# Stacks of q and k filled to 128 rows with zeros in the 16-head attentions

**Trace summary.** How to read it: one execution, slowest core, us unless ns; L and a number is a source line. 1 busy time by engine, 2 the same in 40 slices (tenths; PEclk the granted TensorE clock), 3 DMA queues, 4 the chain that set the end, 5 groups by cost and what they waited for, 6 DMA issues and landing times.

```text
span 3805.9 us, 54433 instructions
## 1 busy us (share of the span) xinstructions
PE 3228.6 (85%) x19392; PEld 1874.0 (49%) x19392; DVE 2567.9 (67%) x6180; ACT 2223.5 (58%) x4842; POOL 1497.1 (39%) x1308
## 2 busy tenths in 40 slices
PE   3767789999999999999998877887888898889876
PEld 1234446765654554445554433654457565544332
DVE  3887976566778867667787898777744555466432
ACT  2445544543766666667666655774666575767532
POOL 1554655343544634233573465545303311112000
PEclk9898999999999999999999999999999898999765
DMA  5122213321200011110100101334324343332210
GB/s 206 45 80 63 79 55 94 97 65 49 77 25 1 1 30 37 49 43 14 48 1 14 31 28 53 94 98 120 95 62 147 108 107 95 82 76 53 52 25 4
DMA packets 193607, 238.39 MB, mean 63 GB/s; under 512 B 36984, under 2 KB 154168, under 8 KB 191288
## 3 DMA queue, kind: packets, MB, share of 16 engines
q1 hardware_dynamic: 169016, 157.43, 14.6%
q0 software_dynamic: 24320, 77.47, 6.7%
HBM read 183.61 MB, written 53.74 MB: 62 GB/s over the span
## 4 chain that ended last, share of the span: by engine, by line
PE 49%; DVE 22%; ACT 11%; issue 8%; POOL 6%; DMA 2%; SPq 1%; DVEq 0%; ACTq 0%; POOLq 0%
PE psum L309 45%; DVE scratch L360 8%; ACT scratch L349 7%; PE psum L325 4%; DVE scratch L372 4%; DVE scratch L380 3%; POOL slots_in L427 2%; POOL scratch L360 2%; ACT L345 2%; DVE scratch L364 2%; POOL scratch L427 2%; ACT L349 2%; DVE scratch L368 1%; DVE scratch L376 1%; SPq L440 1%
## 5 line engine op out<-in xcount | busy, mean ns | idle before, releaser
L349 ACT ACTIVATE scratch<-psum 128x512 f32<-128x512 f32 (+8 forms) x1812 | 841.8, 494 | 848.0 <-PE psum L309 682.5
L309 PE MATMUL psum<-scratch 128*128 128x128 f32 (+15 forms) x8016 | 949.4, 324 | 132.5 <-ACT scratch L349 27.8
L360 POOL TENSOR_TENSOR scratch<-scratch 128x512 f32<-128x512 f32 (+3 forms) x536 | 686.0, 1292 | 820.7 <-DVE scratch L388 307.1
L349 ACT ACTIVATE scratch<-scratch 128x255 f32<-128x255 f32 (+8 forms) x1368 | 619.1, 479 | 476.9 <-DVE scratch L372 242.2
L309 PEld LDWEIGHTS psum<-scratch 128*32 128x32 f32 (+8 forms) x8016 | 593.5, 147 | 521.5 <-issue 216.2
L309 PE MATMUL psum<-scratch,w_constants 128*128 128x512 f32 (+2 forms) x848 | 431.8, 601 | 26.7 <-ACT scratch L349 19.7
L372 DVE TENSOR_TENSOR_SCAN scratch<-scratch 128x512 f32<-128x512 f32 x256 | 414.1, 1618 | 41.6 <-POOL scratch L360 41.6
L360 DVE TENSOR_TENSOR scratch<-scratch,psum 128x512 f32<-128x512 f32 (+2 forms) x532 | 309.4, 586 | 135.3 <-PE psum L309 106.6
L325 PE MATMUL psum<-w_constants,scratch 128*128 128x128 f32 (+2 forms) x1880 | 321.0, 291 | 57.6 <-DVE scratch L360 20.8
L380 DVE TENSOR_REDUCE scratch<-psum 128x2 f32<-128x512 f32 (+2 forms) x336 | 226.0, 677 | 211.5 <-PE psum L309 210.3
L309 PE MATMUL psum<-scratch,w_early 128*128 128x256 f32 (+10 forms) x912 | 300.8, 467 | 71.2 <-DVE scratch L360 43.1
(11 more groups left out here) (106 smaller groups left out, 4275.8 us busy)
## 6 DMA issues: line engine op xcount, KB each, us to landing
scratch<-b_out SPq DMA_DIRECT2D x80, 384.0 KB
slots_out<-scratch SPq DMA_DIRECT2D x112, 128.0 KB, 2.3
q_stack<-scratch SPq DMA_DIRECT2D x72, 192.0 KB, 2.7
scratch<-q_out SPq DMA_DIRECT2D x96, 96.0 KB
scratch<-slots_in SPq DMA_DIRECT2D x16, 512.0 KB
q_out<-scratch SPq DMA_DIRECT2D x40, 192.0 KB, 3.0
scratch<-slots_in SPq DMA_DIRECT2D x16, 448.0 KB
scratch<-q_stack SPq DMA_DIRECT2D x24, 288.0 KB
```

Source lines behind the costliest of these rows:

```text
L309: return self.engine.matmul(out, lhsT, rhs, start=start, stop=stop, **kw)
L349: return self.engine.activation(out, src, function, **kw)
L360: return self.engine.tensor_tensor(out, a, b, op)
```

**Old kernel.**

| | before |
|---|---|
| median of 3 runs | 3800.19 us (3792.7 to 3804.58) |
| the profiled execution | 3807.24 us, its span 3805.9 us |
| TensorE busy (PE) | 3228.6 us, 85% |
| VectorE busy (DVE) | 2567.9 us, 67% |
| ScalarE busy (ACT) | 2223.5 us, 58% |
| GpSimd busy (POOL) | 1497.1 us, 39% |
| chain that ended last | PE 49%, DVE 22%, ACT 11% |
| fillers, 128x512 bf16 | 1040, 331.4 us |

**Task.**

```python
B, S, D = x.shape
H, Dh = (16, 8)
q = (x @ Wq + bq).reshape(B, S, H, Dh)
latent = x @ Wl + bl
k = (latent @ Wk + bk).reshape(B, S, H, Dh)
v = (latent @ Wv + bv).reshape(B, S, H, Dh)
scores = jnp.einsum('bihd,bjhd->bhij', q, k) * SCALE
attn = jax.nn.softmax(scores, axis=-1)
out = jnp.einsum('bhij,bjhd->bihd', attn, v).reshape(B, S, D)
return out @ Wo + bo
```

**Modification.** The maxima's rows move to rows 125 to 127, and the rows between the stack and them (53, or 45 in the masked attention) are filled with zeros by two DMAs for each of a stream's two slots. Scores' products then run over 128 rows, the maxima's over 125. The third 16-head block has its own layout and keeps its rows. Fillers also change: they begin and end a group of their own, unless the bank is marked as `OPEN`, where they add zeros as before; the first kind of expert block no longer lists a free bank while it waits for its gelu.

```diff
@@ -250,6 +250,7 @@
 LATENCY, DMA_LATENCY, LOAD_LATENCY = 80, 2500, 20000
 PATIENCE = 500
+OPEN = "open"
 SCRATCH = 6384
@@ -316,9 +317,9 @@
             self.at = max(self.at, self.free)
         return self.used[int(self.free / self.SPAN)] < self.WANTED * self.SPAN
-    def keep_clock(self, bank, some, zeros):
-
-        self.matmul(bank, some, zeros, start=False, stop=False, skip_group_check=True)
+    def keep_clock(self, bank, some, zeros, is_open):
+
+        self.matmul(bank, some, zeros, start=not is_open, stop=not is_open, skip_group_check=True)
     def transpose(self, out, src, ident):
         self.spend(out, src, 130, 2)
@@ -506,15 +507,18 @@
     def keep_clock(self, until, going):
+
         e = self.engines["pe"]
         until -= (until - e.free) * self.LEFT
         for p in going:
             for bank, *read in p.free_banks if p.engine == "pe" else ():
+                is_open = bool(read) and read[0] is OPEN
+                read = read[is_open:]
                 if all(k in self.value and self.value[k][2] <= e.free for k in read):
                     while e.free + e.keep_time() < until and e.needed():
                         for k in read:
                             e.wait_ge(*self.value[k][:2])
-                        e.keep_clock(bank, *self.keep)
+                        e.keep_clock(bank, *self.keep, is_open)
     def step(self, p, going):
         self.now = p.engine
@@ -924,7 +928,7 @@
             e.matmul(self.b[:, 0:P], self.state if chunk else w["state0"], self.q[:, here], skip_group_check=True)
             for g in range(4):
                 rows = slice(32 * g, 32 * g + 32)
-                open_b = self.b, self["masked", t - 1, 3] if t else self["token", "v_tok"]
+                open_b = self.b, OPEN, self["masked", t - 1, 3] if t else self["token", "v_tok"]
                 e.wait_ge(*(yield self["one_head", t, g], None, open_b))
                 if g:
                     e.wait_ge(*(yield self["masked", t, g - 1]))
@@ -1269,7 +1273,7 @@
             step, j = divmod(i, self.IN_STEP)
             if j == 0 and step:
                 e.wait_ge(*(yield self["o", self.last_of(step - 1)]))
-            e.wait_ge(*(yield self["gelu", i], None, (self.b, self["token", "blocks", 3])))
+            e.wait_ge(*(yield self["gelu", i]))
             w2, at = self.weights(self.ORDER[i])[:, self.w2], self.out_at(i)
             for t in range(n):
                 last = e.matmul(self.b[:, at:at + P], self.h[i % 2][:, t * P:(t + 1) * P], w2[:, t * P:(t + 1) * P], start=(t == 0), stop=(t == n - 1))
@@ -1576,8 +1580,8 @@
     def lay_out(self):
         H = self.HALF
-        self.max_row = self.STACK + (8 if self.masked else 0)
-        self.rows = self.max_row + 3
+        self.filled = self.STACK + (8 if self.masked else 0)
+        self.max_row, self.rows = P - 3, P
         n = TILES * HEADS8 * (HD8 + 1)
         self.xn, self.v_wide = self.take(COLS), self.take(n + 32 - HD8 - 1)
         self.v = self.v_wide[:, 0:n].rearrange("p (t h c) -> p t h c", h=HEADS8, c=HD8 + 1)
@@ -1669,7 +1673,7 @@
         last.then_inc(*self.post("scores", u, i))
     def pe_maxima(self, e, u, i):
-        n, a = self.STACK + (8 if self.masked else 0), v2(self.a, TOKENS)
+        n, a = self.max_row, v2(self.a, TOKENS)
         if u:
             e.wait_ge(*(yield self["exp", u - 1, i], None, (self.b, *self.b_read.values())))
         elif i:
@@ -1877,6 +1881,10 @@
             for i, before in enumerate(self.freed_by if slot else ()):
                 for j in range(N_STREAMS):
                     e.wait_ge(*(yield self.core.parts[j][before]["x_out"]))
+            for name, rows in (("q_zeros", self.q_rows), ("k_zeros", self.k_rows)):
+                zeros = self.core.no_tokens.bitcast(BF16)[0:P - 3 - self.filled]
+                e.dma_start(rows[slot][self.filled:P - 3], over(zeros.unsqueeze(1), [P - 3 - self.filled, self.HALF, TOKENS])).then_inc(
+                    *self.post_dma("rows", slot, name))
             shape = [3, self.HALF, TOKENS]
             e.dma_start(self.k_rows[slot][m], over(self.m["row_ones"].unsqueeze(1), shape)).then_inc(*self.post_dma("rows", slot, "ones"))
             if self.masked:
@@ -2187,9 +2195,9 @@
         bt, g = self.groups[n]
         first, heads, c, wide = self.steps(kind)[step]
         if step:
-            e.wait_ge(*(yield self["exp", kind, n, step - 1], None, (self.b, *self.b_read.values())))
+            e.wait_ge(*(yield self["exp", kind, n, step - 1], None, (self.b, *self.b_open, *self.b_read.values())))
         elif n:
-            e.wait_ge(*(yield self["exp", kind, n - 1, 2], None, (self.b, *self.b_read.values())))
+            e.wait_ge(*(yield self["exp", kind, n - 1, 2], None, (self.b, *self.b_open, *self.b_read.values())))
         e.matmul(self.a[:, 0:heads * wide].rearrange("p (h n) -> p h n", n=wide), self.k_rows[bt][:, c, g, :],
                  self.q_rows[bt][:, 4 * g + first:4 * g + first + heads, P * c:P * c + wide]).then_inc(*self.post("scores", kind, n, step))
@@ -3036,7 +3045,7 @@
 def build(nc, x_dram, out_dram, packed_dram, where, expert_rows, no_tokens):
     with ExitStack() as ctx:
         core = Core(nc, ctx)
-        core.expert_rows = expert_rows
+        core.expert_rows, core.no_tokens = expert_rows, no_tokens
         groups = ["constants"] + list(dict.fromkeys(g for g, _, _ in NETWORK))
         width = {g: packed_dram[g].shape[1] for g in groups}
         shared, where_to = {}, {}
...
```

More of the change, by code:

```diff
@@ L729, in pe @@
                 if n < N:
-                    free = ((self.a, self["acc", bt, 0]),) if n > 1 else ()
+                    free = ((self.a, OPEN, self["acc", bt, 0]),) if n > 1 else ()
                     e.wait_ge(*(yield self["softplus", "delta_raw", bt] if n == 0 else self["cmul", bt, n - 1], None, *free))
@@ L1508, in pe @@
             e.matmul(self.a, here, self.rows["k"]).then_inc(*self.post("spread", "spread_k", i))
-            open_b = self.b, self["normed", "x"]
-            e.wait_ge(*(yield self["state", "kv", i], None, open_b))
+            bank = (self.b, OPEN) if i else (self.b, self["normed", "x"])
+            e.wait_ge(*(yield self["state", "kv", i], None, bank))
             e.matmul(self.a, here, self.rows["g"]).then_inc(*self.post("spread", "spread_g", i))
-            e.wait_ge(*(yield self["scanned", i], None, open_b))
+            e.wait_ge(*(yield self["scanned", i], None, bank))
             e.matmul(self.a, here, self.rows["q"]).then_inc(*self.post("spread", "spread_q", i))
-            e.wait_ge(*(yield self["state", "read_out", i], None, open_b))
+            e.wait_ge(*(yield self["state", "read_out", i], None, bank))
             e.matmul(self.b, w["Wo"], self.h, start=(i == 0), stop=(i == n - 1)).then_inc(*self.post("out", i))
@@ L2168, in pe @@
             e.wait_ge(*(yield self["rope", kind, "logs"]))
-            self.b_read = {"rope": self["rope", kind, "logs"]}
+            self.b_read, self.b_open = {"rope": self["rope", kind, "logs"]}, ()
             for n in range(len(self.groups)):
@@ L2219, in pe_group @@
         self.b_read.pop("values", None)
+        self.b_open = (OPEN,)
     def pe_second(self, e, kind, n):
@@ L2227, in pe_second @@
         last.then_inc(*self.post("pv", kind, n, 1))
-        self.b_read["values"] = self["o_sums", kind, n]
+        self.b_read["values"], self.b_open = self["o_sums", kind, n], ()
     def pe_turn(self, e, kind, n):
```

**Effect.** The edit cost 2.4% of the run time.

The changed kernel takes 3890.64 us (median of 8 runs, 3875.09 to 3897.15), the kernel before 3800.91 us (8 runs, 3791.52 to 3804.58). The ratio is 1.0235 with a 95% interval of 1.0217 to 1.0254: 90 us slower.

What follows compares the result with a forecast made beforehand. TensorE and its granted clock were taken to bound the kernel in both attentions that fill their stacks. The sum was 3800 - 10 (clock) - 5 (fillers) + 3 (issues of zeros) = 3788 us, range 3750 to 3825 us.

Steps and rivals of the forecast that it cites:

- a higher clock: In the non-latent attention, the clock of 0.95 rises if it follows the rows in use; half counted, 10 us gained.
- fewer fillers: The builder's model counts rows and places a third fewer filler products, freeing 19 us of TensorE, mostly idle; 5 us gained.
- the issues of the zeros: Four more issues per stream and attention ahead of the stacks' writes, 0.52 us each, 17 us unhidden; 3 us lost.
- The hedge: While zeros are issued, other streams fill TensorE, so 3 us are counted instead of 17 us.
- The way to the other side: Clock ignores rows while fillers are withheld and falls; time near 3820 us. Slower by over 0.3% had chance 0.24.
- products over 125 and 128 rows: In the attentions, rows are free: these should take about 290 ns, as 80 and 83 rows take 288 and 292.
- the sign of the gain in the attentions: The attentions get faster: 10 us from the clock and 5 us from the fillers, against 3 us for issuing zeros.
- The reshuffled order: Work is reordered everywhere in the kernel; counted, with fillers vanishing from the first expert blocks, as zero, give or take 15 us.

**Why the prediction was wrong.**

The forecast was 3788 us, a little faster, as the sum of a higher clock (-10 us), fewer fillers (-5 us) and the issues of the zeros (+3 us). Measured were 3890.64 us.

The step that failed is the cost of the zeros. The prediction took four issues of zeros at 0.52 us each, 2.1 us a stream, by the median duration of other DMAs of 192 KB on the same queue, and counted 3 us in all. It took an issue's price from DMAs over 128 partitions and never asked over how many DMA engines the new one would run. Fills of 53 rows were carried at 20 GB/s with a DMA share of 0.07, about one engine of 16. At that rate each takes 10.9 us, the queue held SyncE back behind them for 41 to 43 us a stream, and all four streams ran dry: TensorE waited 117.7 us for DMAs in four long waits in the latent attention, where it had waited 1.2 us before. With the same bytes loaded as 48 and 5 rows the DMA share rose to 0.68, the waits fell to 1.5 us and the time to 3766.63 us, where the kernel before took 3790.59 us beside it. **This is the main cause of the measured outcome: each fill of 53 rows went over about one DMA engine and blocked the one queue that all streams share. The fills alone (of 53 and 45 rows), added to the kernel before, made it 150 us slower (3941.43 against 3790.59 us, 98 us of it up to the end of the masked attention), and splitting those of 53 rows took about 111 us off the changed kernel (ratios to before 1.0235 and 0.9943).** The fills of 45 rows are not the cause: their issues took 0.35 to 0.49 us.

The trace of the kernel before had a warning that 0.52 us is no fixed price. Its four fills of 960 KB from the same zeros, at the start of the program, took 0.72 to 8.57 us each to issue on this queue, 15.1 us together.

The hedge, "other streams fill TensorE meanwhile", failed with it. That may hold for a delay of one stream's own work, but a shared issuing queue delays them all: from 1429 to 1457 us no product ran at all.

The way to the other side that was named, a clock that doesn't follow the rows while fillers are withheld, did not happen. In the masked attention the changed kernel had a clock of 0.98 (2690 to 3090 us), and with full stacks and the fills of 48 and 5 rows it was 0.99 (2600 to 3000 us), against 0.95 before. Nor were fillers withheld in the changed kernel: it has 1146 of them against 1040.

That products over 125 and 128 rows cost what those over 72 to 83 did was right: 274 to 285 ns in the changed kernel, 275 to 291 ns before. So was the sign of the gain in the attentions: with the fills of 53 rows split into 48 and 5 the kernel is 22 us faster than before, and with the stacks of before and only the fillers' changes it is equal (ratio 1.0002). Its reasons were only partly right. The clock's share was put at 10 us, all in the masked attention (the latent one was read as 1.00 from one stretch; from 1400 to 1800 us it was 0.99 before). With the split fills, the same order of work and products over only 72 to 83 rows, the clock from 2600 to 3000 us was 0.96 instead of 0.99, but the time rose by only 5 us, within the noise. The fillers did not become a third fewer in the masked attention: with the split fills 190 stood from 2550 to 3050 us against 182 before, though in the whole kernel there were 947 against 1040. The reshuffled order, which was counted as zero, carries most of the gain by the medians: in a second comparison the gain was 24 us, and 19 of them (12 to 25 by the interval) were there with the rows of before in the products. Whether the 128 rows that the builder counts or the added DMAs brought that order is not shown.

**What to carry to other kernels.**

Before a DMA is added, look at the size of its outermost dimension, and split one of 53 rows into 48 and 5: here fills of 53 and of 43 rows went slowly, and those of 45, of 48 and of 5 rows fast, and neither the bytes nor the usual price of an issue told it. A slow DMA on a queue that all streams share is no private delay: price it as time in which every later DMA of every stream stands still. And where a builder orders the work by a model, any change that the model sees can move the time by its new order alone (by 19 us here, with 846 to 1146 fillers placed from one kernel to the next), so an experiment on a mechanism has to keep the order fixed.

**What the runs showed that was not expected.**

- A small DMA can hold its issuing engine for as long as a big one ahead of it: a load of 12 KB over 3 rows took 11.36 us on SyncE's queue where it had taken 0.95 us.
- 53 rows of 4 KB in pieces of 512 bytes moved at 20 GB/s; fills of 45 rows were issued in 0.44 to 0.47 us by the median, and issued as 43 and 2 rows, single issues lasted up to 10.6 us.
- The granted clock in the masked attention was 0.99 with 125 and 128 rows in use and 0.96 with 80 and 83, with every instruction at the same place, by one profile of the second kernel; the two kernels' times differed by 5 us, within the noise.
